# The head of a soft sort on eight cores: convolution in column parts, column scores from a diagonal, tokens turned back by TensorE

## The chip, the cores and the metric

One Trainium2 chip, eight cores, one program on all of them with different data: four cores for each of the two images of the batch. The cores exchange nothing. The metric is device time in microseconds of the slowest core. A file line such as L456 is a line of the kernel before.

## What is computed

The reference takes x of shape (2, 256, 48, 48), reads it as 2304 tokens of 256 channels, and runs a Mamba block over sorted tokens, attention with 128 heads and a top-2 mixture of eight experts. Only the beginning matters here:

```python
x_norm = layernorm(x_tok, norm_g, norm_b)                 # per token, over 256 channels
xz = einsum('bnd,ed->ben', x_norm, in_proj_w)
xp = silu(dwconv(xp, convx_w, convx_b, (1, 2)))           # 4 taps along the tokens
dt = einsum('bdl,kd->blk', xp, xproj_w)[..., :16]
scores = (dt @ dtproj_w.T + dtproj_b) @ imp_w.T           # one score a token
sr = 0.5 + sum_j sigmoid(score_i - score_j)               # soft rank
x_sorted = scatter of x_norm to floor(sr) and floor(sr)+1, weighted by the fraction
xz2 = einsum('bld,ed->bel', x_sorted, m_in_proj_w)        # what the Mamba branches read
```

## The kernel before

`conv_attn_hybrid_kernel` runs six stages one after another, each with its own instruction stream for each engine; the sort is the first and ends in a barrier of all engines of the core (L524). All four cores of an image do the whole sort for all 2304 tokens. Inside `sort_stage` the order on each engine is the order of the code, and semaphores tie the engines together.

**To the normalised tokens.** SP loads x in three parts, then 13 small weights and tables, the last of them the 1 MB projection weight `w_min`; one semaphore counts them all, and VectorE (L438) and ScalarE wait for the whole count. Two of the 13 are `gain_rows`, the norm's gain and bias copied to 128 partitions. TensorE turns x to tokens (L205), ScalarE copies them from PSUM, VectorE makes mean, deviation and the normalised tokens `xn` (L446, 18 instructions), TensorE turns those back to channels (L227), and VectorE and ScalarE write them in turn with gain and bias as `xnT` (L451, L332). GpSimd, when the transposes are done, multiplies `xn` by the gain and adds the bias in place (L422, two instructions over 128x4608); VectorE later splits the result in a high and a low part (L463, L465), which the sort's matmuls take as `xn_high` and `xn_low`.

**Convolution and scores.** For each half e of 256 channels TensorE multiplies by `w_in` in five chunks of columns (512 four times, then 256; L247), four PSUM banks in turn. ScalarE copies each chunk to `padded` (L345) and, after the fifth, writes the first tap with the bias into `conv` (L347). VectorE adds the other three taps, each over all 2304 columns and each waiting for the one before (L456). ScalarE applies silu to each half (L351). Then TensorE makes the row scores, the same score in every partition, chunk by chunk (L261), ScalarE copies them to `srow` (L354), and TensorE makes the column scores, token k*128+p in partition p, by 72 matmuls with one column (L266); VectorE copies those to `scol` (L473). ScalarE waits for that (`col_done`).

**Ranks and sort.** `rank(k)`, 18 times, is one sigmoid of ScalarE over `srow` with `scol` as bias and a running sum (L364). VectorE turns it into places (L481). For each sorted tile t of 384 columns and token tile k ScalarE makes a distance (L409) and VectorE three instructions that give the two parts of a hat function (L506, L514, L519) in a ring of 12, and TensorE multiplies them into the sorted tokens, six matmuls a hat (L279). The order of hats is a list, `ORDER`: sorted tiles 0 and 1 go along with the ranks, two hats behind each rank (a round), the other four tiles follow, 72 hats. Sorted tiles are projected by `project` (L296) and evicted by `take_rows` (L385, L387).

Of the kernel before, what the change touches and what calls it, by code (L numbers as in the profile page):

```python
# [8 lines left out]
FP32R = mybir.dt.float32r  # L9
ALU = mybir.AluOpType  # L10
ACT = mybir.ActivationFunctionType
# [45 lines left out]
def sort_stage(nc, x, w, xtok_dram, xpad, sz_dram):  # L57
# [6 lines left out]
    with ExitStack() as ctx:  # L64
# [40 lines left out]
        gain = sb("gain", [P, 2, CT])  # L105
        gain_rows = sb("gain_rows", [P, 2, DIM])
        stats = sb("stats", [P, TT, 6])
# [33 lines left out]
        fold_mm = sem("fold_mm")  # L141
        row_mm, row_done, col_mm = sem("row_mm"), sem("row_done"), sem("col_mm")
        rank_done, minus_done = sem("rank_done"), sem("minus_done")
        xn_done, parts_done = sem("xn_done"), sem("parts_done")
        dve_step = sem("dve_step")
# [8 lines left out]
        TAKE_EARLY, SPLIT_EARLY, ROWS_EARLY, READ_EARLY = 3, (6, 9), 9, TT - 1  # L154
        WEIGHTS = 12

# [4 lines left out]
        def _(sp):  # L161
# [4 lines left out]
            for dst, src in (  # L166
                (imp[:, :, 0], w["imp_col"]), (dt_bias[:, :], w["dtproj_bcol"]),
                (w_dt[:, :, :], w["dtproj_w"].rearrange("(a p) r -> p a r", p=P)),
                (w_xp[:, :], w["xproj_w"][0:RANK, :]),
                (gain[:, 0, :], w["norm_gcol"]), (gain[:, 1, :], w["norm_bcol"]),  # L170
                (w_in[:, :, :], w["in_wT"].rearrange("(a p) e -> p a e", p=P)),
                (convw[:, :, :], w["convx_w"].rearrange("(a p) o k -> p a (o k)", p=P)),
                (conv_bias[:, :], w["convx_bcol"]),
                (gain_rows[:, 0, :], w["norm_g"].rearrange("(o c) -> o c", o=1).broadcast_to([P, DIM])),
                (gain_rows[:, 1, :], w["norm_b"].rearrange("(o c) -> o c", o=1).broadcast_to([P, DIM])),
                (iota[:, :], w["iota"]),
                (w_min[:, :, :], w["m_in_wT"].rearrange("(a p) e -> p a e", p=P)),
            ):
                sp.dma_start(dst, src).then_inc(weights_in, 16)
# [12 lines left out]
        def _(pe):  # L192
# [58 lines left out]


            pe.wait_ge(act_made, W_SCORE)
            pe.wait_ge(in_done, CT * NC)
            pe.wait_ge(silu_done, CT)
            for n, (c0, cn) in enumerate(CHUNKS):
                if n >= 4:

                    pe.wait_ge(row_done, n - 3)
# [41 lines left out]

            pe.wait_ge(parts_done, 4)

            pe.wait_ge(row_done, NC)
            pe.wait_ge(col_done, 1)
            for n, (t, k) in enumerate(ORDER):
# [11 lines left out]
        def _(act):  # L318
# [20 lines left out]

            act.wait_ge(xtok_out, 16)  # L340
            for e in range(CT):
# [10 lines left out]
            for n, (c0, cn) in enumerate(CHUNKS):  # L352
                act.wait_ge(row_mm, n + 1)
                act.activation(srow[:, c0:c0 + cn], ps[:, n % 4, 0:cn], ACT.Identity,  # L354
                               bias=score_bias[:, 0:1]).then_inc(row_done, 1)

            act.wait_ge(row_done, NC)
            act.wait_ge(col_done, 1)

# [53 lines left out]

        @block.gpsimd
        def _(pool):

            pool.wait_ge(weights_in, 16 * (WEIGHTS + 1))
            pool.wait_ge(back_mm, CT * NC)
            for j, op in enumerate((ALU.mult, ALU.add)):
                if j:  # L420
                    pool.wait_ge(xn_done, 1)
                pool.tensor_tensor(xn[:, :, :], xn[:, :, :], gain_rows[:, j:j + 1, :].broadcast_to([P, TT, DIM]),  # L422
                                   op).then_inc(xn_done, 1)

        @block.vector
        def _(dve):
            step = Chain(dve, dve_step)
            step(dve.memset(eps[:, :], 1e-5))
            for g in range(PAIRS):
# [18 lines left out]
            for n in range(0, CT * NC, 2):  # L448
# [3 lines left out]
                                  ALU.mult, ALU.add).then_inc(xnT_done[0], 1)  # L452
            for e in range(CT):
                dve.wait_ge(tap_done, e + 1)
                for k in range(1, TAPS):
                    ins = dve.scalar_tensor_tensor(conv[:, e, :], padded[:, e, k:k + TOKENS], convw[:, e, k:k + 1],  # L456
                                                   conv[:, e, :], ALU.mult, ALU.add)
                    if k < TAPS - 1:
                        step(ins)
                ins.then_inc(conv_done, 1)  # L460

# [6 lines left out]

            dve.wait_ge(xn_done, 2)
            dve.wait_ge(parts_done, 2)  # L470
            split(xn_high[:, :, :], xn_low[:, :, :], xn[:, :, :], parts_done, 3)
            dve.wait_ge(col_mm, 1)
            dve.tensor_scalar(scol[:, :], ps[:, 7, 0:TT], score_bias[:, 0:1], None, ALU.add).then_inc(col_done, 1)  # L473
            for t in range(SORT_TILES):
                step.mark(dve.memset(first_place[:, t:t + 1], SORT_COLS * t - 0.5))
            step.settle()

            def make_minus(k):
# [1933 lines left out]
```

## Time and profile before

| | |
|---|---|
| median of three runs | 2274.93 us (2270.24 to 2277.8) |
| the profiled execution | 2274.8 us |
| its span, core 3, the slowest | 2272.7 us |
| spans of the eight cores | 2248.0 to 2272.7 us |
| mean granted TensorE clock of core 3 | 0.922 |
| busy: TensorE, VectorE, ScalarE, GpSimd | 84%, 58%, 71%, 33% |
| barrier behind the sort, on core 3 | near 293 us |

The profile is one execution, seen on the slowest core. Busy shares are means over six stages with different limits, so they don't say what the head of the first stage costs; timelines, windows and the waits of the first 110 us do. Row times are microseconds from the span's start, unless marked ns. "x6" are six like instructions in a row, merged; their time then includes small gaps. In brackets stands the time for which the engine was idle before, and what released it. The granted clock is a share of 2.4 GHz.

### The profile page before, as it was taken

What the parts mean: (1) busy time and instruction counts of PE and PEld (TensorE: products, weight loads), DVE (VectorE), ACT (ScalarE), POOL (GpSimd) and SP (SyncE); (2) the same over time, 40 slices, a digit from 0 to 9 for tenths busy, and PEclk for the clock granted to TensorE, in tenths of its full rate; (3) what the DMA queues carried; (4) which work ended last, traced back from release to release, by engine and by line L of the source; (5) the groups of instructions that cost most, each with busy time, mean ns of one, the idle gap of its engine ahead of it and who ended that gap; (6) DMA issues with size and microseconds to landing.
All of it is one profiled execution on the core that took longest, in us unless ns stands there. A gap on an engine that the chain in (4) does not pass through costs nothing. (4 is left out here: it accounts for less than half of the span.)

```text
span 2272.7 us, 71802 instructions; the slowest of 8 cores (2248.0 to 2272.7 us)
## 1 busy us (share of the span) xinstructions
PE 1901.9 (84%) x32388; PEld 1360.4 (60%) x32388; DVE 1322.0 (58%) x1285; ACT 1622.9 (71%) x2219; POOL 739.8 (33%) x415
## 2 busy tenths in 40 slices
PE   6579979753999999898999692888888888869998
PEld 3469934332777777777877571434444444439998
DVE  5577467895999999898999474000000000026765
ACT  4586457664998989787867055999999999962222
POOL 3000000001999999999999212000000000000000
PEclk8699988756999999999999796999999999988999
DMA  3000023235544544465553404000000000012220
GB/s 117 0 1 34 37 106 146 94 101 153 128 117 108 118 110 116 119 148 135 142 134 88 163 33 140 27 27 27 27 27 27 27 27 27 26 48 80 75 94 29
DMA packets 112002, 180.71 MB, mean 80 GB/s; under 512 B 16360, under 2 KB 75256, under 8 KB 109328
## 3 DMA queue, kind: packets, MB, share of 16 engines
q1 hardware_dynamic: 111696, 176.12, 26.8%
q8 instruction: 254, 4.16, 0.8%
q14 instruction: 52, 0.43, 0.1%
HBM read 122.24 MB, written 52.96 MB: 77 GB/s over the span
## 5 line engine op out<-in xcount | busy, mean ns | idle before, releaser
L1318 POOL TENSOR_TENSOR s_hc<-s_h,s_crep 128x768 f32<-128x768 f32 x384 | 687.9, 1840 | 17.6 <-DVE s_h L1349 15.1
L1929 ACT ACTIVATE s_probs<-s_ps 128x1536 f32<-128x1536 f32 (+1 forms) x512 | 616.4, 1410 | 11.1 <-PE s_ps L1985 11.0
L1349 DVE TENSOR_TENSOR_SCAN s_h<-s_decay,s_carry,s_ps 128x768 f32<-128x768 f32 x256 | 441.2, 1792 | 20.1 <-PE s_ps L1180 19.1
L1180 PE MATMUL s_ps<-s_diag,s_duT 128*32 128x128 f32 x13824 | 411.4, 276 | 43.5 <-issue 24.9
L1180 PEld LDWEIGHTS s_ps<-s_diag,s_duT 128*32 128x32 f32 x13824 | 391.7, 111 | 78.3 <-issue 65.8
L1291 ACT ACTIVATE s_decay<-s_delta,s_rates 128x768 f32<-128x768 f32 x384 | 357.1, 931 | 90.5 <-DVE s_h L1349 78.5
L2001 PE MATMUL s_ps<-s_probs,vaug 128*3 128x288 f32 (+7 forms) x6912 | 391.2, 336 | 0.0
L1953 DVE COPY s_y<-s_ps 128x288 f32<-128x288 f32 x64 | 29.3, 458 | 570.6 <-PE s_ps L2001 570.6
L1977 PE MATMUL s_ps<-s_q,s_k 21*128 21x288 bf16 (+8 forms) x3456 | 201.3, 250 | 80.3 <-ACT s_probs L1929 70.9
L1977 PEld LDWEIGHTS s_ps<-s_q,s_k 21*128 21x128 bf16 x3456 | 97.4, 93 | 284.9 <-ACT s_probs L1929 201.0
L1349 DVE TENSOR_TENSOR_SCAN s_h<-s_decay,s_ps 128x768 f32<-128x768 f32 x128 | 213.8, 1734 | 19.3 <-PE s_ps L1180 16.9
L1196 PE MATMUL s_ps<-s_hc,s_strip_sum 128*32 128x384 f32 x1536 | 151.3, 498 | 34.0 <-POOL s_hc L1318 33.0
L2001 PEld LDWEIGHTS s_ps<-s_probs,vaug 128*3 128x3 f32 x6912 | 120.8, 84 | 83.3 <-ACT s_probs L1929 0.7
L2222 ACT ACTIVATE s_hidden<-s_ps,s_b 128x576 f32<-128x576 f32 x64 | 47.4, 743 | 147.3 <-PE s_ps L2184 147.2
L279 PE MATMUL s_ps<-s_hat_parts,s_xn_high 128*128 128x384 f32 x432 | 113.6, 345 | 25.9 <-DVE s_hat_parts L519 25.9
L1237 ACT ACTIVATE s_diag<-s_ident,s_bT 128x128 f32<-128x128 f32 x384 | 129.1, 387 | 1.8 <-DMA s_bT<-bT 1.8
L1252 ACT ACTIVATE s_scaled<-s_duT,s_bT 128x256 f32<-128x256 f32 x288 | 127.4, 494 | 0.7 <-PE s_ps L1176 0.5
L1985 PE MATMUL s_ps<-s_eye,s_later 32*128 32x32 bf16 x2304 | 113.0, 175 | 0.0
L1196 PEld LDWEIGHTS s_ps<-s_hc,s_strip_sum 128*32 128x32 f32 x1536 | 52.8, 111 | 82.8 <-issue 41.5
L279 PEld LDWEIGHTS s_ps<-s_hat_parts,s_xn_high 128*128 128x128 f32 x432 | 77.9, 191 | 31.4 <-DVE s_hat_parts L519 19.8
L2184 PE MATMUL s_ps<-s_xsplit,expert_high 128*128 128x288 f32 x512 | 91.4, 301 | 1.2 <-ACT s_hidden L2222 1.2
L1049 POOL TENSOR_TENSOR s_diag<-s_ident,s_bT 128x512 f32<-128x512 f32 x6 | 6.0, 1038 | 255.1 <-DVE s_diag L1049 255.1
(236 smaller groups left out, 2649.9 us busy)
## 6 DMA issues: line engine op xcount, KB each, us to landing
s_delta<-delta SPq DMA_DIRECT2D x92, 384.0 KB, 4.7
expert_raw<-in_W_dram SPq DMA_DIRECT2D x16, 1024.0 KB, 7.5
s_k<-kparts SPq DMA_DIRECT2D x128, 81.0 KB
u<-s_u SPq DMA_DIRECT2D x8, 1152.0 KB, 4.2
delta<-s_big SPq DMA_DIRECT2D x8, 1152.0 KB, 4.4
duT<-xpad SPq DMA_DIRECT2D x16, 576.0 KB, 3.7
s_duT<-duT SPq DMA_DIRECT2D x24, 384.0 KB, 4.3
s_crep<-bc SPq DMA_DIRECT2D x96, 96.0 KB, 3.1
```

Source lines behind the costliest of these rows:

```text
L279: last = nc.tensor.matmul(ps[:, 2 * (t % 2) + a, 0:SORT_COLS], lhsT.bitcast(FP32R), rhs.bitcast(FP32R), start=(k == 0 and i == 0), stop=(k ...
L1180: last = nc.tensor.matmul(drive(n)[STRIP * s:STRIP * (s + 1), k * P:(k + 1) * P], duT[:, q % 3, k, STRIP * g:STRIP * (g + 1)], diag[:, dia ...
L1196: last = nc.tensor.matmul(ps[STRIP * g:STRIP * (g + 1), c, 0:HALF], strip_sum[:, :], hc[:, quad % 2 * QUAD + g, c * HALF:(c + 1) * HALF], ...
L1237: act.activation(diag[:, diag_slot(row, m), k, s, :], ident[:, :], ACT.Identity, scale=tokens_b(row)[:, k, n:n + 1]).then_inc(diag_act, 1)
L1252: act.activation(scaled[:, k, :, :, s, :], pair.rearrange("p j (g c) -> p j g c", g=QUAD), ACT.Identity, scale=tokens_b(q // DT)[:, k, n:n ...
L1291: act.activation(decay[:, n % DECAYS, :], delta[:, q % 2, g, :], ACT.Exp, scale=rates[:, d, rate:rate + 1]).then_inc(decayed, 1)
L1318: pool.tensor_tensor(hc[:, n % RING, :], h[:, n % RING, :], crep[:, m, :], ALU.mult).then_inc(weighted, 1)
L1349: dve.tensor_tensor_scan(h[:, n % RING, :], decay[:, n % DECAYS, :], drive(n), before, ALU.mult, ALU.add).then_inc(scanned, 1)
L1929: act.activation(probs[:, n % PROBS, :, 0:width], ps[:, at:at + UNIT_BANKS, 0:width], ACT.Exp, scale=HEAD_DIM ** -0.5).then_inc(probs_done, 1)
L1977: last = nc.tensor.matmul(ps[:, UNIT_BANKS * (n % 2) + b, c:c + cols], k[rows, s, kt * P:(kt + 1) * P], q[rows, s, q0:q0 + cols], start=Tr ...
L1985: last = nc.tensor.matmul(ps[:, UNIT_BANKS * (n % 2) + b, c:c + PICKED], later[rows, :], eye[rows, :], start=False, stop=True)
L2001: last = nc.tensor.matmul(ps[32 * i:32 * i + 3, Y_BANK + half, at:at + cols], vaug[:, GANG * gang + i, kt, :], probs[:, (gang * PER + m) % ...
```

## The change

Only `sort_stage` changes. (1) SP no longer loads `gain_rows`, and the whole GpSimd block is gone. (2) The convolution runs in three column parts (0 to 1022, 1022 to 2046, 2046 to 2304): ScalarE writes the centre tap of each chunk from PSUM straight into `conv`, then copies the chunk to `padded`; VectorE adds taps 0, 2, 3 to a part when its chunks are there; silus of the first half's parts stand between the second half's chunks on ScalarE; a row chunk waits only for the silus that it reads. (3) Column scores are no longer made by matmuls: VectorE multiplies each row chunk by the identity, in place of the old `xn`, and sums blocks of 128 columns. (4) The split tokens come from `xnT`: TensorE turns it back pair by pair of token tiles into PSUM banks 4 to 7, and VectorE reads each pair twice, for high and low part; two pairs before the row scores' sums, two behind them, five in the rounds k = 0, 2, 4, 6, 8. (5) The split of `w_min` stands ahead of the convolution, six small memsets at VectorE's start.

```diff
-        WEIGHTS = 12
+        WEIGHTS = 10
+        CONV_PARTS = [(0, 2), (2, 4), (4, NC)]
+        SILU_BEHIND = {(1, 1): (0, 0), (1, 2): (0, 1), (1, 3): (0, 2)}
+        BACK_FIRST = 2
...
@@ sync
-                (gain_rows[:, 0, :], w["norm_g"].rearrange("(o c) -> o c", o=1).broadcast_to([P, DIM])),
-                (gain_rows[:, 1, :], w["norm_b"].rearrange("(o c) -> o c", o=1).broadcast_to([P, DIM])),
...
@@ tensor
+            def turn_back(pair):
+                if pair >= 4:
+                    pe.wait_ge(xn_split, pair - 3)
+                for j in range(2):
+                    k = 2 * pair + j
+                    for a in range(CT):
+                        last = nc.tensor.transpose(ps[:, 4 + pair % 4, j * DIM + a * P:j * DIM + (a + 1) * P],
+                                                   xnT[:, a, k * P:(k + 1) * P], ident[:, :])
+                last.then_inc(again_mm, 1)
+            for pair in range(BACK_FIRST):
+                turn_back(pair)
             pe.wait_ge(act_made, W_SCORE)
             pe.wait_ge(in_done, CT * NC)
-            pe.wait_ge(silu_done, CT)
             for n, (c0, cn) in enumerate(CHUNKS):
+                part = next(i for i, (first, end) in enumerate(CONV_PARTS) if c0 + cn <= conv_columns(i).stop)
+                pe.wait_ge(silu_done, len(CONV_PARTS) + part + 1)
...
-            for k in range(TT):
-                for a in range(CT):
-                    last = nc.tensor.matmul(ps[:, 7, k:k + 1], conv[:, a, k * P:(k + 1) * P], w_score[:, a, 0:1],
-                                            start=(a == 0), stop=(a == CT - 1))
-            last.then_inc(col_mm, 1)
+            for pair in range(BACK_FIRST, PAIRS):
+                turn_back(pair)
             def sort(n):
                 t, k = ORDER[n]
+                if t == 0 and k % 2 == 0:
+                    pe.wait_ge(xn_split, k // 2 + 1)
...
@@ scalar
             for e in range(CT):
                 for c, (c0, cn) in enumerate(CHUNKS):
                     n = e * NC + c
                     act.wait_ge(in_mm, n + 1)
+                    act.activation(conv[:, e, c0:c0 + cn], ps[:, n % 4, 0:cn], ACT.Identity, bias=conv_bias[:, e:e + 1],
+                                   scale=convw[:, e, 1:2]).then_inc(tap_done, 1)
                     act.activation(padded[:, e, 1 + c0:1 + c0 + cn], ps[:, n % 4, 0:cn], ACT.Copy).then_inc(in_done, 1)
-                act.wait_ge(in_done, (e + 1) * NC)
-                act.activation(conv[:, e, :], padded[:, e, 0:TOKENS], ACT.Identity, bias=conv_bias[:, e:e + 1],
-                               scale=convw[:, e, 0:1]).then_inc(tap_done, 1)
-            for e in range(CT):
-                act.wait_ge(conv_done, e + 1)
-                act.activation(conv[:, e, :], conv[:, e, :], ACT.Silu).then_inc(silu_done, 1)
+                    if (e, c) in SILU_BEHIND:
+                        silu(*SILU_BEHIND[e, c])
+            silu(1, 0)
+            silu(1, 1)
+            keep_row(0)
+            silu(1, 2)
+            for n in range(1, NC):
+                keep_row(n)
...
@@ vector
+            def split_tokens(pair):
+                dve.wait_ge(again_mm, pair + 1)
...
+                dve.tensor_scalar(high, ps[:, 4 + pair % 4, :], 1.0, None, ALU.mult).then_inc(high_done, 1)
+                dve.wait_ge(high_done, pair + 1)
+                dve.tensor_tensor(low, ps[:, 4 + pair % 4, :], xn_high[:, tiles, :].rearrange("p k c -> p (k c)"),
+                                  ALU.subtract).then_inc(xn_split, 1)
+            for e in range(CT):
+                for part in range(len(CONV_PARTS)):
+                    dve.wait_ge(in_done, e * NC + chunks_left(part))
+                    dve.wait_ge(tap_done, e * NC + chunks_left(part))
+                    cols = conv_columns(part)
+                    for k in (0, 2, 3):
+                        ins = dve.scalar_tensor_tensor(conv[:, e, cols], padded[:, e, cols.start + k:cols.stop + k],
+                                                       convw[:, e, k:k + 1], conv[:, e, cols], ALU.mult, ALU.add)
...
+            for pair in range(BACK_FIRST):
+                split_tokens(pair)
+            for n, (c0, cn) in enumerate(CHUNKS):
...
+                dve.wait_ge(row_done, n + 1)
+                dve.tensor_tensor(own, srow[:, c0:c0 + cn].rearrange("p (k j) -> p k j", j=P),
+                                  ident[:, :].rearrange("p (o j) -> p o j", o=1).broadcast_to([P, cn // P, P]),
+                                  ALU.mult).then_inc(col_masked, 1)
+                dve.wait_ge(col_masked, n + 1)
+                dve.reduce_sum(scol[:, tiles], own, mybir.AxisListType.X).then_inc(col_done, 1)
+            for pair in (2, 3):
+                split_tokens(pair)
...
@@ in the loop over hats
+                    if t == 0 and k % 2 == 0 and k // 2 + 4 < PAIRS:
+                        split_tokens(k // 2 + 4)
```

## Rows read from the trace of the kernel before

**Rows 1.** The page of the slowest core, its first line.

```profile
span 2272.7 us, 71802 instructions; the slowest of 8 cores (2248.0 to 2272.7 us)
```

**Rows 2.** Timeline of ScalarE, 0 to 96 us: start, us, engine, line, what [idle before, releaser].

```profile
37.68 0.60 ACT L345 ACTIVATE s_chan<-s_ps 128x512 f32<-128x512 f32 x1 [1.03 <-PE s_ps L247]
...
50.11 0.60 ACT L345 ACTIVATE s_chan<-s_ps 128x512 f32<-128x512 f32 x1 [1.50 <-PE s_ps L247]
...
68.94 2.12 ACT L351 ACTIVATE xpad<-xpad 128x2304 f32<-128x2304 f32 x1 [5.71 <-DVE xpad L456]
74.64 0.69 ACT L354 ACTIVATE s_srow<-s_ps,s_score_bias 128x512 f32<-128x512 f32 x1 [3.57 <-PE s_ps L261]
...
80.65 0.47 ACT L354 ACTIVATE s_srow<-s_ps,s_score_bias 128x256 f32<-128x256 f32 x1 [0.18 <-PE s_ps L261]
92.61 1.28 ACT L364 ACT_TABLE_LOAD   x1 [11.48 <-DVE s_scol L473]
93.91 2.21 ACT L364 ACTIVATE xpad<-s_srow,s_scol 128x2304 f32<-128x2304 f32 x1
```

**Rows 3.** Timeline of TensorE, 0 to 110 us.

```profile
28.73 4.50 PE L227 MATMUL s_ps<-s_ident,xpad 128*128 128x128 f32 x20 [0.34 <-DVE s_xnT L451]
...
71.21 9.40 PE L261 MATMUL s_ps<-xpad,s_w_score 128*128 128x512 f32 x20 [20.09 <-ACT xpad L351]
80.45 11.80 PE L266 MATMUL s_ps<-s_w_score,xpad 128*128 128x1 f32 x72
...
106.41 0.84 PE L279 MATMUL s_ps<-s_hat_parts,s_xn_high 128*128 128x384 f32 x2
...
107.37 0.84 PE L279 MATMUL s_ps<-s_hat_parts,s_xn_high 128*128 128x384 f32 x2
```

**Rows 4.** Timeline of VectorE, 0 to 100 us.

```profile
21.44 0.29 DVE L439 COPY s_w_imp<-s_imp 128x256 f32<-128x256 f32 x1 [2.11 <-DMA s_w_min<-in_m_in_wT_dram]
...
44.74 24.17 DVE L456 SCALAR_TENSOR_TENSOR xpad<-s_chan,s_convw,xpad 128x2304 f32<-128x2304 f32 x6 [11.09 <-ACT xpad L347]
...
70.08 2.29 DVE L465 TENSOR_TENSOR s_min_parts<-s_w_min,s_min_parts 128x2048 fp32r<-128x2048 f32 x1
72.48 2.56 DVE L463 TENSOR_SCALAR s_xn_high<-xpad 128x4608 fp32r<-128x4608 f32 x1
75.08 4.96 DVE L465 TENSOR_TENSOR s_xn_low<-xpad,s_xn_high 128x4608 fp32r<-128x4608 f32 x1
```

**Rows 5.** Line 456, all six; then those that start before 53 us.

```profile
L456 DVE SCALAR_TENSOR_TENSOR xpad<-s_chan,s_convw,xpad x6: 2612/2619/11027, 44.7 to 66.3; 128x2304 f32<-128x2304 f32 x6
...
L456 DVE SCALAR_TENSOR_TENSOR xpad<-s_chan,s_convw,xpad x1: 11027/11027/11027, 44.7 to 44.7; 128x2304 f32<-128x2304 f32 x1
```

**Rows 6.** Timeline of GpSimd, 0 to 100 us.

```profile
33.38 19.96 POOL L422 TENSOR_TENSOR xpad<-xpad,s_gain_rows 128x4608 f32<-128x4608 f32 x2 [32.94 <-PE s_ps L227]
```

**Rows 7.** Windows of 3 us: length, busy time (count) of each engine, clock, DMA share, GB/s.

```profile
18.00:21.00 3.00, 0.00 (x0) 0.00 (x0) 1.29 (x18) 0.31 (x1) 0.00 (x0) 0.75 1.05 403
30.00:33.00 3.00, 3.00 (x16) 2.82 (x14) 0.97 (x2) 1.55 (x2) 0.00 (x0) 0.50 0.00 0
54.00:57.00 3.00, 0.00 (x0) 0.00 (x0) 2.96 (x2) 1.19 (x1) 0.00 (x0) 0.50 0.00 0
72.00:75.00 3.00, 3.00 (x6) 1.29 (x5) 2.89 (x2) 0.36 (x1) 0.00 (x0) 0.65 0.00 0
```

**Rows 8.** Groups by shape, 0 to 100 us: busy us, mean ns | idle before.

```profile
L345 ACT ACTIVATE s_chan<-s_ps 128x512 f32<-128x512 f32 x8 | 4.8, 597 | 8.8 <-PE s_ps L247 8.8
...
L451 DVE TENSOR_SCALAR s_xnT<-s_ps,s_gain 128x512 f32<-128x512 f32 x4 | 3.1, 804 | 2.1 <-PE s_ps L227 2.1
L332 ACT ACTIVATE s_xnT<-s_ps,s_gain 128x512 f32<-128x512 f32 x4 | 3.1, 778 | 5.5 <-PE s_ps L227 5.5
```

**Rows 9.** Groups by shape of VectorE, whole span: the nearest row sum.

```profile
L1732 DVE TENSOR_REDUCE s_longest<-s_square 128x1 f32<-128x576 f32 x4 | 3.0, 748 | 1.3 <-POOL s_square L1651 1.3
```

**Rows 10.** Window of 20 us in the rank rounds, columns as in rows 7.

```profile
120.00:140.00 20.00, 14.82 (x77) 12.82 (x77) 14.36 (x43) 20.00 (x25) 0.00 (x0) 1.00 0.01 1
```

More of the change, by code:

```diff
@@ L105, in sort_stage @@
         gain = sb("gain", [P, 2, CT])
-        gain_rows = sb("gain_rows", [P, 2, DIM])
         stats = sb("stats", [P, TT, 6])
@@ L141, in sort_stage @@
         fold_mm = sem("fold_mm")
-        row_mm, row_done, col_mm = sem("row_mm"), sem("row_done"), sem("col_mm")
+        row_mm, row_done, col_masked = sem("row_mm"), sem("row_done"), sem("col_masked")
         rank_done, minus_done = sem("rank_done"), sem("minus_done")
-        xn_done, parts_done = sem("xn_done"), sem("parts_done")
+        again_mm, high_done, xn_split, parts_done = sem("again_mm"), sem("high_done"), sem("xn_split"), sem("parts_done")
         dve_step = sem("dve_step")
@@ L154, in sort_stage, with conv_columns, chunks_left @@
         TAKE_EARLY, SPLIT_EARLY, ROWS_EARLY, READ_EARLY = 3, (6, 9), 9, TT - 1
-        WEIGHTS = 12
+        WEIGHTS = 10
+        CONV_PARTS = [(0, 2), (2, 4), (4, NC)]
+        SILU_BEHIND = {(1, 1): (0, 0), (1, 2): (0, 1), (1, 3): (0, 2)}
+        BACK_FIRST = 2
+        def conv_columns(part):
+            first, end = CONV_PARTS[part]
+            return slice(max(CHUNKS[first][0] - 2, 0), CHUNKS[end][0] - 2 if end < NC else TOKENS)
+        def chunks_left(part):
+            return CONV_PARTS[part][1]
         def three_products(high, low, other_high, other_low):
@@ L299, in project @@
                     last.then_inc(proj_ready, 1)
-            pe.wait_ge(parts_done, 4)
+            pe.wait_ge(parts_done, 2)
             pe.wait_ge(row_done, NC)
-            pe.wait_ge(col_done, 1)
             for n, (t, k) in enumerate(ORDER):
@@ L340, in _, with silu, keep_row @@
             act.wait_ge(xtok_out, 16)
+            def silu(e, part):
+                act.wait_ge(conv_done, e * len(CONV_PARTS) + part + 1)
+                cols = conv_columns(part)
+                act.activation(conv[:, e, cols], conv[:, e, cols], ACT.Silu).then_inc(silu_done, 1)
+            def keep_row(n):
+                c0, cn = CHUNKS[n]
+                act.wait_ge(row_mm, n + 1)
+                act.activation(srow[:, c0:c0 + cn], ps[:, n % 4, 0:cn], ACT.Identity,
+                               bias=score_bias[:, 0:1]).then_inc(row_done, 1)
             for e in range(CT):
@@ L344, in _ @@
                     act.wait_ge(in_mm, n + 1)
+                    act.activation(conv[:, e, c0:c0 + cn], ps[:, n % 4, 0:cn], ACT.Identity, bias=conv_bias[:, e:e + 1],
+                                   scale=convw[:, e, 1:2]).then_inc(tap_done, 1)
                     act.activation(padded[:, e, 1 + c0:1 + c0 + cn], ps[:, n % 4, 0:cn], ACT.Copy).then_inc(in_done, 1)
-                act.wait_ge(in_done, (e + 1) * NC)
-                act.activation(conv[:, e, :], padded[:, e, 0:TOKENS], ACT.Identity, bias=conv_bias[:, e:e + 1],
-                               scale=convw[:, e, 0:1]).then_inc(tap_done, 1)
-            for e in range(CT):
-                act.wait_ge(conv_done, e + 1)
-                act.activation(conv[:, e, :], conv[:, e, :], ACT.Silu).then_inc(silu_done, 1)
[L352 to L355, printed above, removed]
+                    if (e, c) in SILU_BEHIND:
[6 more added lines that the diff above has]
+                keep_row(n)
             act.wait_ge(row_done, NC)
-            act.wait_ge(col_done, 1)
+            act.wait_ge(col_done, NC)
             def rank(k):
@@ L412, in _ @@
             take_rows(SORT_TILES - 1)
[L414 to L423, printed above, removed]
         @block.vector
@@ L428, in _ @@
             step(dve.memset(eps[:, :], 1e-5))
+            for t in range(SORT_TILES):
+                step.mark(dve.memset(first_place[:, t:t + 1], SORT_COLS * t - 0.5))
             for g in range(PAIRS):
@@ L452, in _ @@
                                   ALU.mult, ALU.add).then_inc(xnT_done[0], 1)
[L453 to L460, printed above, removed]
             def split(high, low, value, done, count):
@@ L467, in _ @@
             split(min_parts[:, 0, :, :], min_parts[:, 1, :, :], w_min[:, :, :], parts_done, 1)
[L469 to L475, printed above, removed]
+            def split_tokens(pair):
+                dve.wait_ge(again_mm, pair + 1)
+                tiles = slice(2 * pair, 2 * pair + 2)
+                high, low = (part[:, tiles, :].rearrange("p k c -> p (k c)").bitcast(FP32R) for part in (xn_high, xn_low))
+                dve.tensor_scalar(high, ps[:, 4 + pair % 4, :], 1.0, None, ALU.mult).then_inc(high_done, 1)
+                dve.wait_ge(high_done, pair + 1)
+                dve.tensor_tensor(low, ps[:, 4 + pair % 4, :], xn_high[:, tiles, :].rearrange("p k c -> p (k c)"),
+                                  ALU.subtract).then_inc(xn_split, 1)
@@ new lines, in _ @@
+            for e in range(CT):
+                for part in range(len(CONV_PARTS)):
+                    dve.wait_ge(in_done, e * NC + chunks_left(part))
+                    dve.wait_ge(tap_done, e * NC + chunks_left(part))
+                    cols = conv_columns(part)
+                    for k in (0, 2, 3):
+                        ins = dve.scalar_tensor_tensor(conv[:, e, cols], padded[:, e, cols.start + k:cols.stop + k],
+                                                       convw[:, e, k:k + 1], conv[:, e, cols], ALU.mult, ALU.add)
+                        if k < TAPS - 1:
+                            step(ins)
+                    ins.then_inc(conv_done, 1)
@@ new lines, in _ @@
+            for pair in range(BACK_FIRST):
+                split_tokens(pair)
+            masked = xn[:, :, :].rearrange("p k c -> p (k c)")
+            for n, (c0, cn) in enumerate(CHUNKS):
+                tiles = slice(c0 // P, (c0 + cn) // P)
+                own = masked[:, c0:c0 + cn].rearrange("p (k j) -> p k j", j=P)
+                dve.wait_ge(row_done, n + 1)
[4 more added lines that the diff above has]
+                dve.reduce_sum(scol[:, tiles], own, mybir.AxisListType.X).then_inc(col_done, 1)
```

## The prediction

> **What bounds the kernel now.** I read the span first [rows 1], then the first 110 us engine by engine, because the diff touches nothing else. The sort is a chain that all later stages wait behind: a barrier closes it and no core waits for another, so a microsecond off the chain before the first rank is a microsecond off every core's end. The point to watch is the first rank activation, at 93.91 us [rows 2].
>
> Read backwards from there. ScalarE's table load at 92.61 waited 11.48 us for the column scores (L473) [rows 2]. Those waited for 72 single-column matmuls (L266) that ran 11.80 us from 80.45 [rows 3]: no other work lies beside them. Before them TensorE made the row scores for 9.40 us from 71.21 [rows 3], which waited for the last silu (68.94 to 71.06) [rows 2], which waited for six convolution taps on VectorE, 24.17 us from 44.74 [rows 4]. The first tap could start only when ScalarE had evicted a whole half and written its first tap.
>
> Inside the six taps one row stands out: the first took 11.03 us, the median tap 2.62 [rows 5]. GpSimd's two multiplications and additions over the tokens ran 19.96 us from 33.38, so to 53.34 [rows 6], and the slow tap ends at 55.77: 53.34 plus 2.4, one tap's usual length. So VectorE did not run slowly, it stood still until GpSimd was done. 11.03 - 2.62 = 8.4 us of the chain is that hold. The Trainium skill (SBUF — State Buffer, section SBUF: two separate sides) states that GpSimd and VectorE share a port pair as an exclusive lock, which a VectorE instruction with two SBUF inputs also needs; the trace agrees, a two-input tap stood until GpSimd's end.
>
> **The change, part by part.** All times below are on the old time axis, the shift of the start is taken off last.
>
> Start: two loads of 128 KB leave SP's queue ahead of the 1 MB load that VectorE waited 2.11 us for [rows 4]. At the 403 GB/s of 18 to 21 us [rows 7] 256 KB are 0.65 us, and at half that rate 1.3; two issues fewer also let the big load start earlier. I take 1.1. Ends: 0 (the store of the tokens fills the gap) and 2.1, the whole wait. Six small memsets move to VectorE's idle start: nothing.
>
> Split of the projection weights moves ahead of the taps: from 68.91 (the taps' end) to 72.48, 3.6 us [rows 4]. VectorE is idle from 33.7 to 39, so this costs nothing; without that gap it would cost its 3.6.
>
> Taps: ScalarE writes the centre tap straight from PSUM, 0.78 us for 512 columns, then the copy, 0.60 [rows 8], overlapping by some 0.1 each: 1.2 us a chunk, against 1.7 to 2.1 between chunks from TensorE. The second chunk, ready at 37.68 [rows 2], is done at 39.0, and there VectorE starts its first part, not at 44.74. A tap over 2304 columns takes 2.62 [rows 5]; the two-input subtractions of 4608 and 2048 columns, 4.96 and 2.29 [rows 4], give 1.04 ns a column, which leaves 0.22 fixed for a tap. A part of 1022 or 1024 columns is then 1.28 a tap, the last one (258) 0.49: 3.85 + 3.85 + 1.45 = 9.15 us a half, 18.3 in all against 15.7 unheld. First half: 39.0 to 48.2. Second half: its first part to 52.05. Its next part needs the chunk ready at 50.11 [rows 2]. Two chunks before it, at 50.1 - 2 x 2.1 = 45.9, ScalarE sets out on 1.2 for that chunk, 1.28 for a table load, 1.0 for a silu (2.12 for 2304 columns [rows 2]), 1.2, 1.0 and 1.2: 52.9. VectorE waits 0.85. Taps end at 52.9 + 3.85 + 1.45 = 58.2, against 68.9.
>
> Row scores: their first chunk needs the fourth silu, at 55.0, so the whole group moves from 71.21 to 55.1. The clock was at 0.50 from 54 to 57, soon after TensorE had stopped [rows 7], so I let it repeat its old course: first chunk 3.4 us, the others 1.7, the last row evicted at 81.12 - 16.1 = 65.0. The later silus (57.9 and 59.5) fit in between.
>
> Turned-back tokens: 36 transposes more on TensorE at 4.50/20 = 0.23 us [rows 3], 8.1 in all at the low clock. Eight lie between projection and row scores, where TensorE is idle for 3.8 us, the rest behind the row scores or in gaps of the rank rounds: nothing. On VectorE, each pair of tiles is read out of PSUM twice, 0.80 for 512 columns [rows 8] and about 0.75 for the subtraction: 1.55 a pair, 14 us for nine, against 7.5 for the old split. Old cost on the chain: none (it ran beside the row scores). New: two pairs stand between taps and diagonals, 58.2 to 61.3; the next two behind the last column score, while the first rank runs (2.2 us plus the 1.28 table load, so they end before its successor needs them); five in the rank rounds.
>
> Column scores: mask and row sum of 512 columns. Mask 0.16 + 512 x 1.04 ns = 0.69; the sum, from a reduction of 576 columns in 0.75 [rows 9], 0.68; with the wait between, 1.42 a chunk, 0.85 for the last. VectorE is at 61.3 when the second row chunk is there, so it is never short: 61.3 + 4 x 1.42 + 0.85 = 67.9. The table load follows, the first rank starts at 69.25. The step it replaces: 11.80 us of matmuls go, 0.85 + a queue of VectorE's own is left.
>
> Rank rounds: 20 us hold 25 of ScalarE's instructions, four a round, so 3.2 us a round; ScalarE is busy 20.00 of 20.00, VectorE 14.36 [rows 10], 2.3 a round. Five rounds get 1.55 more: 3.85 against 3.2, and the rounds between have 0.9 to spare, while ScalarE needs a place only a whole rank (2.2) after it can be made. I take 0. What is queued behind each split is the hat products of that round; if all were exposed, 5 x 1.55 = 7.8.
>
> **Sum**: 93.91 - 69.25 = 24.7, plus 1.1: **25.8 us less**. From the profiled execution's 2274.8 (its span is 2272.7) that gives 2249.0; the median of the three runs, 2274.93, is the same for this purpose. VectorE works without a pause from 52.9 to 67.9 in the new head, so its terms decide: splits and sums 20% dearer add 2 us; a later start of the clock does not, until the last row comes after 66.
>
> One rule weighed, for it makes short instructions cheaper than I do. My fixed costs are the rows': 0.22 us a tap, 0.16 a two-input instruction, and 0.80 - 0.53 = 0.27 for a read out of PSUM [rows 8]. The Trainium skill (VectorE: DVE Perf Modes, section The TRN2 errata) gives a table by which an instruction costs 58 cycles beside its columns from SBUF and 120 from PSUM, at 0.96 GHz 0.06 and 0.12 us; by it the 20 instructions of VectorE behind 52.9 would come to 2 to 3 us less, an estimate of 2246.5. The table is contradicted by this trace's 0.80, and the section itself says that a two-input addition was measured at 151 cycles beside its columns, which is the rows' 0.16.
>
> The clock: with transposes TensorE was busy 3.00 of 3.00 us from 30 to 33 and stayed at 0.50 [rows 7], the lower level (1.2 GHz); with matmuls it had begun to rise by 75 [rows 7]. So I don't count on the eight transposes in the gap. Had they held the higher level, the first row chunk would take 1.7, and the sum would still be 25.8, since VectorE is last.
>
> **Rivals.** (A) *VectorE still stands still*: the 11.03 us have another cause, and the first tap stays 8.4 us too long. For: nothing but that the hold is inferred. Against: the end 2.4 us after GpSimd's. VectorE would be 8.4 late from 42 on: 2257. (B) *The row scores stay at the low clock*, because silus and evictions break them up: 4 x 3.4 + 1.7 = 15.3 us, last row at 71.2, first rank 4.2 us later: 2253. It is inside the range. (C) *VectorE falls behind in the rank rounds*: up to 7.8 us: 2257. (D) *Slower*: TensorE's clock does not come back in the hat products. Before, it was low when they began, three products taking 0.96 us (106.41 to 107.37) [rows 3], and rose under a backlog that kept it busy; in the new kernel the products come late in five rounds, with transposes between. At 0.50 a hat takes 1.92 us instead of half. In the rank rounds that is 3.84 a round against 3.2: 11 us; in the 72 hats behind them 0.96 each: 69. It decides from 26 / 0.96 = 27 exposed hats on: with all, 2249 + 80 = 2329. Against: at 3.84 us of work for a round of 3.2 the backlog builds by itself and the engine is never idle, which is how it rose before. (E) *It does not do what it says*, since ScalarE reloads tables between copies and silus. Six loads of 1.28 are 7.7 us, some half of it hidden: 2253. Against: rows evicted with a bias at 74.64 follow a silu with no load [rows 2].
>
> **Chances.** Forecast 76% (2244 to 2254, B in part within), A 4%, B beyond it and E together 6%, C 6%, D 4%; 4% for a gain that is only half as large or absent for a reason I don't see. The range reaches from 2242 (start gains 2.1, VectorE's new terms 20% cheaper, and the 0.2% that runs scatter) to 2258 (A and C): that leaves out about one in eight. A measurement of this kernel can tell 0.3%, 6.8 us, from no change. Every case but D and the last lies below 2268: faster 0.92, within 0.3% 0.03, slower 0.05.
>
> **What would show it.** First rank at 68.2 on the same core; all taps at 1.3 us or less, none of 11; the last sum at 66.8, with VectorE and not TensorE ahead of it; rank rounds of 3.2 us; the hat products at clock 1.00 from the third or fourth round on; every later stage as long as before. A first tap of over 5 us would refute the hold; rounds over 3.3 us the free split; a first rank before 66 would mean that the sums or the PSUM reads are cheaper than their rows.

## The result, and the profile after

The changed kernel took 2249.63 us (median of ten runs), the kernel before 2274.51 in as many. The medians are 24.9 us apart. The ratio is 0.9873, with a 95% interval of 0.9838 to 0.9908: 21 to 37 us less; a second comparison gave 0.9874 (0.9833 to 0.9916). The forecast was 2249.0. Executions in which the cores of one die ran at a lower clock, and took some per cent longer, are left out of the ratios; all those of the kernel before with diagonals (below) were such, and only its head is read.

The page, slowest core again core 3:

```profile
span 2242.5 us, 71787 instructions; the slowest of 8 cores (2221.2 to 2242.5 us)
...
PE 1892.8 (84%) x32352; PEld 1350.7 (60%) x32352; DVE 1324.1 (59%) x1322; ACT 1627.2 (73%) x2231; POOL 719.6 (32%) x413
```

GpSimd's busy time fell by 20.2 us, VectorE's rose by 2. The span is 30.2 us shorter, but single spans scatter: over the eight cores it is 18 to 38 shorter, and the mean time from the sort's end to the core's end is 1966.9 us before and 1967.6 after. The gain is all ahead of the first rank.

Timeline of ScalarE on core 3, columns as in [rows 2]:

```profile
44.15 1.28 ACT L364 ACT_TABLE_LOAD   x1
...
50.66 1.09 ACT L364 ACTIVATE xpad<-xpad 128x1022 f32<-128x1022 f32 x1
53.76 1.06 ACT L364 ACTIVATE xpad<-xpad 128x1024 f32<-128x1024 f32 x1 [2.01 <-DVE xpad L500]
54.75 0.69 ACT L369 ACTIVATE s_srow<-s_ps,s_score_bias 128x512 f32<-128x512 f32 x1
...
57.55 0.69 ACT L369 ACTIVATE s_srow<-s_ps,s_score_bias 128x512 f32<-128x512 f32 x1 [1.81 <-PE s_ps L283]
...
61.85 0.48 ACT L369 ACTIVATE s_srow<-s_ps,s_score_bias 128x256 f32<-128x256 f32 x1 [0.17 <-PE s_ps L283]
63.99 1.28 ACT L396 ACT_TABLE_LOAD   x1 [1.66 <-DVE s_scol L517]
65.28 2.22 ACT L396 ACTIVATE xpad<-s_srow,s_scol 128x2304 f32<-128x2304 f32 x1
```

The first rank starts at 65.28, 28.6 us earlier than in [rows 2]. The one table load for the silus (44.15) stands inside the second half, and no other follows until the first rank's, as the eviction at 74.64 in [rows 2] let one expect. The table load at 63.99 has waited 1.66 us, not 11.48, and still for VectorE's scores.

Timeline of VectorE:

```profile
19.14 0.29 DVE L462 COPY s_w_imp<-s_imp 128x256 f32<-128x256 f32 x1 [1.49 <-DMA s_w_min<-in_m_in_wT_dram]
...
35.80 13.04 DVE L500 SCALAR_TENSOR_TENSOR xpad<-s_chan,s_convw,xpad 128x1022 f32<-128x1022 f32 x12 [1.69 <-ACT s_chan L379]
49.79 5.37 DVE L500 SCALAR_TENSOR_TENSOR xpad<-s_chan,s_convw,xpad 128x1024 f32<-128x1024 f32 x6 [0.95 <-ACT s_chan L379]
55.08 0.68 DVE L489 TENSOR_SCALAR s_xn_high<-s_ps 128x512 fp32r<-128x512 f32 x1
55.80 0.69 DVE L491 TENSOR_TENSOR s_xn_low<-s_ps,s_xn_high 128x512 fp32r<-128x512 f32 x1
...
57.73 0.68 DVE L513 TENSOR_TENSOR xpad<-s_srow,s_ident 128x512 f32<-128x512 f32 x1
58.45 0.69 DVE L517 TENSOR_REDUCE s_scol<-xpad 128x4 f32<-128x512 f32 x1
...
63.49 0.42 DVE L517 TENSOR_REDUCE s_scol<-xpad 128x2 f32<-128x256 f32 x1
...
69.97 0.68 DVE L489 TENSOR_SCALAR s_xn_high<-s_ps 128x512 fp32r<-128x512 f32 x1
```

The first tap row holds twelve taps of all three lengths in 13.04 us, none held; all eighteen take 18.4 us of work, the six of [rows 4] took 24.17. The silu at 53.76 waits 2.01 us for them, and VectorE waited 0.95 for the chunk before 49.79 (I had 0.85). From there to 63.9 it has no pause: two splits, then a product and a sum a chunk. Reads out of PSUM took 0.68, not the 0.80 of [rows 8]. The instruction of that row also takes gain and bias from two columns, which is a likely reason; no run tests it.

Timeline of TensorE:

```profile
26.43 3.59 PE L235 MATMUL s_ps<-s_ident,xpad 128*128 128x128 f32 x20 [0.34 <-DVE s_xnT L474]
...
30.79 17.28 PE L255 MATMUL s_ps<-s_xnT,s_w_in 128*128 128x512 f32 x40
47.90 1.22 PE L268 MATMUL s_ps<-s_ident,s_xnT 128*128 128x128 f32 x8
51.89 2.82 PE L283 MATMUL s_ps<-xpad,s_w_score 128*128 128x512 f32 x4 [2.77 <-ACT xpad L364]
54.87 6.95 PE L283 MATMUL s_ps<-xpad,s_w_score 128*128 128x512 f32 x16 [0.16 <-ACT xpad L364]
61.65 1.91 PE L268 MATMUL s_ps<-s_ident,s_xnT 128*128 128x128 f32 x16
...
74.79 0.98 PE L300 MATMUL s_ps<-s_hat_parts,s_xn_high 128*128 128x384 f32 x2 [2.25 <-DVE s_hat_parts L565]
```

The 72 single-column matmuls of [rows 3] are gone. The eight transposes sit in the gap behind the projection; the row scores start at 51.89. Twenty transposes at the front took 3.59 us on this core where [rows 3] had 4.50.

Windows of 3 us in the first rank rounds, columns as in [rows 7]:

```profile
72.00:75.00 3.00, 0.75 (x4) 0.38 (x3) 1.86 (x7) 3.00 (x5) 0.00 (x0) 0.50 0.00 0
78.00:81.00 3.00, 3.00 (x13) 2.60 (x12) 2.97 (x10) 3.00 (x5) 0.00 (x0) 0.64 0.00 0
81.00:84.00 3.00, 2.88 (x17) 2.56 (x15) 2.36 (x7) 3.00 (x5) 0.00 (x0) 1.00 0.02 5
```

With 0.75 us of work in three TensorE is at 0.50; once the hat products come it is busy almost throughout, and the clock is 1.00 from about 80.

To compare kernels I take the same four points on every core: VectorE's copy of the importance weights (start), the first rank, the last rank and the next stage's first instruction (sort's end). Means of the eight cores, in us:

| | start | start to first rank (lowest to highest core) | ranks | last rank to sort's end |
|---|---|---|---|---|
| before | 21.3 | 72.5 (71.7 to 73.7) | 53.6 | 145.0 to 145.8 |
| after | 19.1 | 46.9 (45.9 to 47.7) | 53.7 | 145.0 to 145.9 |
| changed kernel again | 19.8 | 47.5 (45.4 to 48.9) | 53.7 | 145.0 to 145.5, four cores 152.0 to 152.4 |
| GpSimd's work put back | 18.8 | 63.6 (61.9 to 64.1) | 53.6 | 150.6 to 151.3 |
| before without GpSimd's work | 20.7 | 64.0 (62.0 to 65.6) | 53.6 | four 145.0 to 145.1, four 153.9 to 154.4 |
| the two loads put back | 21.5 | 47.4 (46.3 to 48.2) | 53.7 | two 145.1, six 152.4 to 153.1 |
| one column part | 19.3 | 54.1 (53.3 to 55.4) | 53.7 | 145.1 to 146.3 |
| before with diagonals | 21.2 | 65.8 (65.5 to 66.2) | 53.7 | six 145.0 to 146.0, two 155.9 and 156.1 |
| columns by matmul again | 19.3 | 56.3 (54.9 to 57.8) | 53.7 | 145.6 to 146.2 |
| splits in the rounds twice | 19.0 | 47.0 (45.3 to 49.5) | 54.5 | 145.3 to 146.4 |
| sums ahead of splits | 19.6 | 46.7 (44.7 to 49.0) | 53.7 | six 145.0 to 145.4, two 152.2 and 152.5 |
| the same, TensorE kept busy | 19.3 | 46.9 (45.7 to 48.9) | 53.7 | four 145.0 to 145.3, four 152.0 to 152.5 |

### The profile page after: what moved, and what is told of

Same layout as the page of the kernel before. It is cut to its first block and busy times, and to the rows that moved or that the text cites. A ratio compares the mean times of both kernels' runs of the same rounds, so it can differ in the third digit from the quotient of the medians.

```text
span 2242.5 us, 71787 instructions; the slowest of 8 cores (2221.2 to 2242.5 us)
## 1 busy us (share of the span) xinstructions
PE 1892.8 (84%) x32352; PEld 1350.7 (60%) x32352; DVE 1324.1 (59%) x1322; ACT 1627.2 (73%) x2231; POOL 719.6 (32%) x413
## 5 line engine op out<-in xcount | busy, mean ns | idle before, releaser
L1226 PEld LDWEIGHTS s_ps<-s_diag,s_duT 128*32 128x32 f32 x13824 | 392.4, 111 | 80.3 <-issue 66.2
L2268 ACT ACTIVATE s_hidden<-s_ps,s_b 128x576 f32<-128x576 f32 x64 | 47.4, 744 | 144.2 <-PE s_ps L2230 144.1
L1242 PEld LDWEIGHTS s_ps<-s_hc,s_strip_sum 128*32 128x32 f32 x1536 | 54.2, 111 | 79.3 <-issue 45.4
L2031 PEld LDWEIGHTS s_ps<-s_eye,s_later 32*128 32x128 bf16 x2304 | 84.6, 92 | 6.4
```

The source lines that it names most:

```text
L1226: last = nc.tensor.matmul(drive(n)[STRIP * s:STRIP * (s + 1), k * P:(k + 1) * P], duT[:, q % 3, k, STRIP * g:STRIP * (g + 1)], diag[:, dia ...
L1242: last = nc.tensor.matmul(ps[STRIP * g:STRIP * (g + 1), c, 0:HALF], strip_sum[:, :], hc[:, quad % 2 * QUAD + g, c * HALF:(c + 1) * HALF], ...
L2031: last = nc.tensor.matmul(ps[:, UNIT_BANKS * (n % 2) + b, c:c + PICKED], later[rows, :], eye[rows, :], start=False, stop=True)
```

## The experiments

**GpSimd's work, put back into the changed kernel.**

```diff
+            for j, op in enumerate((ALU.mult, ALU.add)):
...
+                pool.tensor_tensor(xn[:, :, :], xn[:, :, :], iota[:, 0:DIM].rearrange("p (o c) -> p o c", o=1)
+                                   .broadcast_to([P, TT, DIM]), op).then_inc(xn_done, 1)
```

> The changed kernel with two GpSimd instructions over the old normalised tokens put back (128x4608, a product and a sum with a table, their result unused; the diagonals wait for them). The head is measured from VectorE's copy of the importance weights (the first instruction behind the weight loads) to the first rank: 46.2 us in the changed kernel on core 3. If GpSimd holds VectorE's two-input instructions (my reason): the first tap stands still until at least the end of GpSimd's first instruction, one VectorE instruction lasts over 4 us, and the head is 50 to 60 us. If the hold was only a coincidence: all taps stay at 1.3 us and the head within 0.5 of 46.2.

GpSimd's timeline on core 2, its two instructions merged and then the second alone, and VectorE's:

```profile
30.85 20.84 POOL L454 TENSOR_TENSOR xpad<-xpad,s_iota 128x4608 f32<-128x4608 f32 x2 [30.41 <-PE s_ps L236]
...
40.88 10.80 POOL L454 TENSOR_TENSOR xpad<-xpad,s_iota 128x4608 f32<-128x4608 f32 x1
```

```profile
31.04 10.85 DVE L489 TENSOR_SCALAR s_min_parts<-s_w_min 128x2048 fp32r<-128x2048 f32 x1
41.92 11.91 DVE L491 TENSOR_TENSOR s_min_parts<-s_w_min,s_min_parts 128x2048 fp32r<-128x2048 f32 x1
53.76 18.31 DVE L511 SCALAR_TENSOR_TENSOR xpad<-s_chan,s_convw,xpad 128x1022 f32<-128x1022 f32 x18
```

GpSimd runs from 30.85 to 51.69. VectorE's split of the projection weights lies in that time: 10.85 us for an instruction of 1.22, 11.91 for one of 2.29, 19.3 us of standing still, and then 18 taps at their usual length. GpSimd's two instructions end at 40.81 and 51.69, and the two on VectorE at 41.89 and 53.83, 1.08 and 2.14 us later, about their own lengths of 1.22 and 2.29: each stood until one of GpSimd's was done and then ran. GpSimd's second took 10.80 us where its first took 9.96, so it probably waited for VectorE in its turn. The head is 63.6 us, 16.7 longer: behind the projection's start the last tap ends 16.2 us later (40.6 against 24.4), and the rest comes with this execution's row scores, at a clock of 0.50 and then 0.81. I had said 50 to 60: I had looked at the first tap, 5 us later, and not at the split ahead of it, which is caught first and by both. The hold is shown, and so is that it met an instruction with one SBUF tensor as input too, the one of 1.22 us. By the Trainium skill (SBUF — State Buffer, section SBUF: two separate sides) an instruction in a two-port mode takes the shared pair as well as one with two SBUF inputs; the trace agrees, as far as 2048 columns in 1.22 us, 0.6 ns each against 1.04 in a two-input instruction, are such a mode.

**GpSimd's work, taken out of the kernel before.** The GpSimd block and the wait for it go, nothing else.

> The kernel before with GpSimd's two instructions taken out (gain and bias are then missing from the tokens that are sorted, not from the scores). Hold theory: the first tap takes 2.6 us instead of 11.0 and the head, copy of the importance weights to first rank, falls from 72.5 to 64.1 us on core 3. Rival, the 11 us have another cause: 72.5, first tap 11.

VectorE on core 3:

```profile
44.34 15.77 DVE L445 SCALAR_TENSOR_TENSOR xpad<-s_chan,s_convw,xpad 128x2304 f32<-128x2304 f32 x6 [11.23 <-ACT xpad L347]
...
83.57 0.24 DVE L461 TENSOR_SCALAR s_scol<-s_ps,s_score_bias 128x18 f32<-128x18 f32 x1 [12.41 <-PE s_ps L266]
```

Six taps in 15.77 us instead of 24.17, the longest 2.62. On every core the last tap ends 8.4 us earlier behind the projection's start (26.5 against 34.9). The head is 64.0, 8.5 less (I had 8.4). What is still there is the wait of 12.41 us for the column scores.

**The two loads, put back.**

> The changed kernel with the two loads of 128 KB back in SP's queue, unused. VectorE's copy of the importance weights started at 21.3 us before and 19.1 after, means of the eight cores. My term for the loads is 1.1 us (0.65 to 1.3 by bandwidth): 20.2. If the loads make the whole shift: 21.3. If the start only scatters between executions: 19.1 or anything between, with x's own landing moving as well. The head behind it stays at 46.2.

The start is at 21.5. The four executions with the loads give 20.7 to 21.5, mean 21.2, the eight without 18.8 to 19.8, mean 19.3, while TensorE's first transposes lie at the same place in all (mean of the cores 8.1 to 8.7 us), so x did not land at another time. The loads cost 1.9 us. The 1 MB load was issued at 11.9 with them (11.84 to 12.03) and at 11.0 without (10.56 to 11.39). This 0.9 us of issue and the 0.65 to 1.3 of bytes, an estimate, would together make 1.6 to 2.2, so they seem to add; no run parts them. I had taken 1.1 for both.

**One column part.** `CONV_PARTS = [(0, NC)]`, one silu a half, the first behind the last chunk.

> The changed kernel with the convolution in one column part: each tap over all 2304 columns, one silu a half, row scores behind the last silu. If the column parts are worth something (my reason): taps start some 4 us later, the row scores start near 61 instead of 51.9, and the head is 53 to 55 us instead of 46.2. Rival, the parts' fixed costs and waits eat what they win: within 1 us of 46.2.

54.1: the parts are worth 7.2 us, as expected. Behind the projection's start the first tap comes 4.2 us later than in the changed kernel, the row scores 7.6 (core 3).

**Column scores, both ways.** In the kernel before, diagonals for the matmuls, behind VectorE's token split; in the changed kernel, the matmuls for the diagonals.

> The kernel before with the column scores from the diagonals, nothing else changed. VectorE is busy with the old token split until 80.0, so by my reading the sums start there and take 4 x 1.36 + 0.85 = 6.3: column scores at 86.3 instead of 92.5, head 66.3 us instead of 72.5. Rival: the whole 11.8 us of matmuls go, less one last chunk: head 61.5. Rival 2: the sums are as dear as the matmuls: 72.

> The changed kernel with the column scores by 72 single-column matmuls behind the row scores again, no diagonals. VectorE's 6.2 us of sums go, TensorE's 11.8 stand on the chain from 61.6: column scores at 73.6, head 56 us instead of 46.2. Rival, the sums on VectorE cost the chain as much: 46 to 48.

VectorE with diagonals in the kernel before (core 5), then TensorE with the matmuls back in the changed one (core 3):

```profile
75.09 4.96 DVE L459 TENSOR_TENSOR s_xn_low<-xpad,s_xn_high 128x4608 fp32r<-128x4608 f32 x1
80.08 0.69 DVE L472 TENSOR_TENSOR xpad<-s_srow,s_ident 128x512 f32<-128x512 f32 x1
...
85.82 0.42 DVE L476 TENSOR_REDUCE s_scol<-xpad 128x2 f32<-128x256 f32 x1
```

```profile
56.40 6.28 PE L283 MATMUL s_ps<-xpad,s_w_score 128*128 128x512 f32 x16 [1.03 <-ACT xpad L371]
62.51 12.80 PE L288 MATMUL s_ps<-s_w_score,xpad 128*128 128x1 f32 x72
```

In the kernel before the sums start at 80.08, when the token split lets them, and end at 86.24: head 65.8, so 6.7 of the 11.8 us are won. In the changed kernel the matmuls stand alone on the chain from 62.51 for 12.80 us: head 56.3, 9.4 more. The step is worth more there, since the old token split no longer stands in its way.

**The splits in the rank rounds, done twice.**

```diff
+                if again:
+                    step(dve.tensor_scalar(high, ps[:, 4 + pair % 4, :], 1.0, None, ALU.mult))
+                    step(dve.tensor_tensor(low, ps[:, 4 + pair % 4, :], xn_high[:, tiles, :]..., ALU.subtract))
```

> The changed kernel with the five token splits of the rank rounds done twice each (1.33 us more in every second round). The first to the last rank take 53.6 us before and after. If rounds have only VectorE's free time as slack (6.4 - 2 x 2.3 = 1.8 us in two rounds, of which one split takes 1.33): each of the five falls behind by about 0.9, and the ranks take 56 to 58 us. If the buffers hide this too: 53.6 to 54.5. The sort's end moves by as much as the ranks.

Its window of 20 us in the rounds, columns as in [rows 10]:

```profile
80.00:100.00 20.00, 15.49 (x71) 14.34 (x70) 19.69 (x52) 19.93 (x25) 0.00 (x0) 0.85 0.00 1
```

VectorE is busy 19.69 of 20.00 us and ScalarE 19.93: the ranks lengthen by 0.8 us in all, 54.5, the upper end of the second case and far from the first. Behind the second rank the step from one rank to the next stays at its 3.2 us in all but two cases, on every core the tenth step with 3.4 and the twelfth with 3.85: until then VectorE seems to have a lead that hides the delay. So one split in each second round is free (53.7), and even two nearly are.

**Two tries at a better order.** First the two early splits behind the diagonals; then also three dense matmuls in TensorE's gap.

> The changed kernel with the two early token splits moved behind the diagonals (order of VectorE only). The diagonals then wait for the row scores; the last of these is evicted at 62.3 in the changed kernel and the last sum ended at 63.9, so the head can fall by 0.7 us: 45.5 instead of 46.2 on core 3. Rival, VectorE's queue is no longer the limit at all: 43.5 (2.7 less). Total 2249, less than 0.1% from the changed kernel's, not to be told in the times.

> As sums_first, and three dense matmuls of 512 columns into an unused bank in TensorE's gap between projection and row scores, their result unread. If the clock level at the start of the row scores costs (2.5 us between the first two row chunks instead of 1.7), they keep it at or above 0.81 and the head falls by another 0.8 to 1.5 us: 44.0 to 44.7. If the clock is at 0.81 there anyway or the matmuls run into the first row chunk: 45.5 or more.

> The changed kernel unchanged, beside the two above: 2249 us, ratio 0.987 to 0.990 to the kernel before; head 46 to 47.5 us over the cores; copy of the importance weights at 19.1 (mean of the cores), as in all executions without the two loads; ranks 53.6; the rest of the sort 145 to 146 us where the clock stays at 1.00 in it, 150 to 153 on cores that are at 0.81 for some 80 us of it, as in the run with the loads back.

VectorE on core 3 with the sums first:

```profile
49.12 5.37 DVE L500 SCALAR_TENSOR_TENSOR xpad<-s_chan,s_convw,xpad 128x1024 f32<-128x1024 f32 x6 [0.32 <-ACT s_chan L379]
55.72 0.69 DVE L510 TENSOR_TENSOR xpad<-s_srow,s_ident 128x512 f32<-128x512 f32 x1 [1.23 <-ACT s_srow L369]
...
58.24 0.69 DVE L510 TENSOR_TENSOR xpad<-s_srow,s_ident 128x512 f32<-128x512 f32 x1 [1.10 <-ACT s_srow L369]
...
63.45 0.42 DVE L514 TENSOR_REDUCE s_scol<-xpad 128x2 f32<-128x256 f32 x1
```

VectorE now waits for rows (1.23, 1.10, then 0.30 and 0.31), and the last sum ends at 63.87, where it ended before (63.91). The 2.65 us of splits gave nothing on this core, since TensorE and ScalarE were just as late. What they wait for is the clock. Windows of 54 to 57 us of the same execution, core 3 (head 46.3), then core 4 (head 44.7):

```profile
54.00:57.00 3.00, 3.00 (x6) 1.26 (x5) 1.73 (x3) 1.14 (x3) 0.00 (x0) 0.59 0.00 0
```

```profile
54.00:57.00 3.00, 2.31 (x6) 1.11 (x7) 2.34 (x4) 1.81 (x4) 0.00 (x0) 1.00 0.00 0
```

On core 3 the clock had fallen in the gap and was only coming back; on cores 4 and 5, after a gap as long (3.9 us), it had stayed at 1.00.

The head mixes this with the front transposes, which no edit here touches: from the copy to the start of the projection a core takes 10.4 to 13.0 us, whatever the kernel. So I compare from the projection's start to the first rank. The two lines of core 4 with the sums first, of core 4 with the three matmuls too, and of core 1 of the changed kernel again, where the clock also stayed at 1.00:

```profile
31.25 15.70 PE L255 MATMUL s_ps<-s_xnT,s_w_in 128*128 128x512 f32 x40
64.44 2.22 ACT L396 ACTIVATE xpad<-s_srow,s_scol 128x2304 f32<-128x2304 f32 x1
```

```profile
32.84 15.70 PE L255 MATMUL s_ps<-s_xnT,s_w_in 128*128 128x512 f32 x40
66.02 2.22 ACT L398 ACTIVATE xpad<-s_srow,s_scol 128x2304 f32<-128x2304 f32 x1
```

```profile
32.92 15.70 PE L255 MATMUL s_ps<-s_xnT,s_w_in 128*128 128x512 f32 x40
66.75 2.22 ACT L396 ACTIVATE xpad<-s_srow,s_scol 128x2304 f32<-128x2304 f32 x1
```

| projection's start to first rank | clock 1.00 from projection to last row | clock fell to 0.50 by the row scores | clock 0.81 in projection and later row scores |
|---|---|---|---|
| changed kernel again | 33.8 (core 1) | 33.8, 34.8 and 35.7 (cores 7, 0, 6) | 36.3 to 36.4 |
| sums ahead of splits | 33.2 (cores 4, 5) | 34.5 to 34.9 (cores 0 to 3) | 36.2 and 36.5 |
| the same, TensorE kept busy | 33.2 (cores 4 to 7) | none | 35.8 to 35.9 |

Where the clock stays up, the new order is worth 0.65 us, about the 0.7 that I expected; where it falls, it gives nothing that shows, and that the clock can fall there my expectation of the first try had left out. The three matmuls cost nothing (33.2 with and without them), no core that had them fell to 0.50 before its last row, and against the cores that fell they win 1.3 to 1.7. That the clock stayed up because of them rests on four cores of one execution. By the head alone (45.7 to 46.0 against 44.7) they would seem to cost 1.2 us, but that lies ahead of the projection. Both together are worth 1.3 us on the cores outside 0.81 (33.2 against a mean of 34.5) and 0.5 on the others, less than 0.1% of the whole. The heads, means of 46.7 and 46.9 against 46.9 and 47.5, don't show it, and the ratios to the kernel before, 0.9917 (0.9885 to 0.9949) and 0.9868 (0.9825 to 0.9911), can't be told from 0.9874.

## Why the prediction was right, and which terms were off

- **The hold by GpSimd** (8.4 us): right. 8.5 when its work alone goes, 16.7 when it comes back into the new order.
- **The loads** (1.1): too small, they are 1.9. Issue time and bandwidth seem to add, I took about one of them. With the scatter the start moved by 2.2, on core 3 by 2.3.
- **Taps and column parts** (second half done 24.2 us after the projection's start): 24.4 measured on core 3, each tap of 1022 columns 1.28 as the two-row slope gave. Undoing the parts cost 7.2.
- **Row scores** (last row 31.0 after the projection's start): 31.5; the first two rows were there after 2.9 and 2.8 us more, where I had 3.4 and 1.7, the others after 1.7.
- **Splits and sums** (last sum 33.9 after it): 33.1. Each read out of PSUM was 0.68, not 0.80, and a chunk 1.33, not 1.42. By the fixed costs of the Trainium skill (VectorE: DVE Perf Modes, section The TRN2 errata), which I weighed against my rows, it would by my estimate have been 2 to 3 us less; 0.8 is what it was, so in the sum the trace is nearer to the rows. For the reads out of PSUM it is the other way round: 0.68 less 0.53 for the columns leaves 0.15 us, near the table's 0.12, and my 0.80, which I had held against the table, was the row of another kind of instruction.
- **First rank** (24.7 less, start apart): 25.6 less over the eight cores, with core 3 at 26.3. On core 3 0.9 of it is from the front transposes, which no term of mine held and which the change does not touch; over the eight cores they took 0.3 longer (copy to projection 12.2 us against 11.9), so this is scatter. Behind the projection's start the gain is 25.4 on core 3 and 25.9 over the eight.
- **Rank rounds** (0): right, 53.6 to 53.7, with a margin larger than I had worked out.
- **Start, head and sum**: 25.8 forecast; 27.8 measured at the first rank and at the sort's end (292.8 to 265.0); 21 to 37 in the times. That the median came out 0.6 us from the forecast is luck, since the terms were short by 2.0 us together and single executions scatter over 10. I had named a first rank before 66 as a sign that sums or reads are cheaper than their rows. It came at 65.28, but of the 2.9 us under 68.2 only 0.8 are theirs; 1.2 are the start and 0.9 the front transposes, so the sign was too broad.
- **Rivals.** A (still held): refuted, no tap over 1.29. B (low clock in all row scores): refuted, from the third chunk on each took 1.7 on all eight cores (on core 6 of the changed kernel again the third still took 2.5). C (rounds): refuted. D (hat products at 0.50): refuted, 1.00 from about 80. E (table reloads): refuted by the one load.

The 7 us more on some cores in the last column of the table of stages I did not forecast; the last section is on them.

## To carry to other kernels

An instruction many times longer than its equals may be held and not slow: look for what ended one usual length before its end, here GpSimd 2.4 us before. When work moves off a chain, ask what stands in the queue of the engine that takes over: the diagonals won 6.7 us behind the old split and 9.4 in the new order. A queue that is full to the last microsecond may still not be the limit alone: where TensorE's clock had fallen it was as late as VectorE, and relieving VectorE gave nothing. And measure an edit from a point behind everything that it does not touch: 1.2 us of scatter ahead of the projection hid what the three matmuls won.

## What the runs showed of the hardware beyond that

In some executions TensorE's clock stood at 0.81, between its two levels, through most of the sort on some cores, always in pairs of neighbours (2 to 5 of the changed kernel again, 6 and 7 with the sums first, 0 to 5 with the loads back, all eight with GpSimd's work back). The same 30 us of the same kernel in the same execution, core 2 and then core 0:

```profile
150.00:180.00 30.00, 30.00 (x154) 30.00 (x154) 18.34 (x53) 19.09 (x36) 0.00 (x0) 0.81 0.14 51
```

```profile
150.00:180.00 30.00, 30.00 (x175) 30.00 (x174) 23.49 (x68) 20.80 (x40) 0.00 (x0) 1.00 0.14 54
```

TensorE is busy throughout on both, with 154 matmuls against 175. From the last rank to the sort's end such a core takes 150.6 to 156.1 us instead of 145.0 to 146.4; in the changed kernel 7 us, a quarter of this change's gain. It came with and without each part of the change, so it is no effect of one of them; how often it comes in the kernel before can't be said from its one profile. A shorter stretch at 0.81 stood in the projection and just behind it in both profiles that the forecast is held against, 10.2 to 15.2 us on every core: in the changed kernel the projection took 17.28 us with it, and 15.70 on a core that stayed at 1.00 (lines above). The long stretch is a likely part of the scatter from 2241.6 to 2251.7 us among the changed kernel's times, but that is argued, not shown. Single profiles should be compared by their stages, not by their spans.
